# The first expert's output ahead of the router's ranks, with filler products in three idle stretches of TensorE

## The chip, the cores and the metric

The kernel runs on one core of a Trainium2 chip. The metric is the device time of one execution in microseconds (us). Five engines work side by side, each through its own queue of instructions in order, and they wait for each other through semaphores: TensorE (PE; its weight loads are PEld), VectorE (DVE), ScalarE (ACT), GpSimd (POOL) and SyncE (SP, which here issues all DMA transfers). TensorE writes its results into PSUM, eight banks of 128 partitions x 512 fp32 values.

## The reference, cut to what matters

Two layers of a small transformer over 1024 tokens of width 128. Each of the six blocks adds its result to `x`:

```python
x = x + gated_linear_attention(layernorm(x))   # GLA: 4 heads, a state of 32 x 64 per head, gates per step
x = x + cross_attention(layernorm(x), ctx)     # 16 heads
x = x + moe_layer(layernorm(x)) # short attention over 2 positions, then 8 experts
x = x + t5_attention(layernorm(x))             # 16 heads, relative position bias
x = x + similarity_attention(layernorm(x), ctx)
x = x + quantised_ffn(layernorm(x))
```

The change touches the experts and the start of GLA. The experts are

```python
gate = softmax(x @ router.T)                       # [tokens, 8]
top_probs, top_idx = top_k(gate, 2)
h_mid = gelu(einsum('th,ehf->etf', x, moe_w1))     # f = 256
expert_out = einsum('etf,efh->eth', h_mid, moe_w2)
weights = where expert e is among the token's two: its gate, else 0
moe_out = einsum('eth,et->th', expert_out, weights)
```

All eight experts are computed for all tokens, and the weight (0 for six of them) is applied when the output is added up. GLA is a recurrence `S = exp(g) * S + k v; o = q S`, which the kernel works off in chunks of 64 tokens.

## The kernel before, in words

The code is written out by hand: for each engine there is one function that issues its instructions in a fixed order, with explicit waits and increments of semaphores. Nothing is reordered by a scheduler.

**Experts.** Tokens are in two halves of 512. Operands of the fp16 products are split in a high and a low half, and each product is made of three (high x high, high x low, low x high).

- TensorE: the router's product for 8 tiles (L1151, 8 columns each, fp32), then `hidden(e, u)` (L1165): for each of 4 parts j (two blocks of f x two halves of the tokens) 3 products of 512 columns into bank 0, 1, 3 or 4. Part j waits until ScalarE has taken the part of the expert before out of the same bank (`gel_ready`). Then `expert_out(e, u)` (L1178): for each half of the tokens 24 products of 128 columns into bank 5 or 6. It waits for the low halves of the hidden layer (`hid_lo`), the split weights (`w2_split`) and, per half, for `acc_ready`: VectorE has added up what stood in the bank.
- ScalarE: for each part gelu (L752) from the bank into HF and a cast to the high half HID (L747). Its table of functions is loaded when gelu first comes.
- VectorE: the router's softmax (L1736 to L1741), two comparisons of all pairs of experts (L1744, L1745), `hidden_low(0, 0)` (four low halves, L1731), then the ranks from the comparisons (L1749 to L1751), the gate (L1752), and `acc_ready` increased by 2, which releases the first expert's output. Then for each expert the low halves of the next one and `gated_sum(e, u)` (L1762), eight operations that add gate times output to X.
- GpSimd splits the weights in high and low: w1 for expert e + 1 (L462, L464) as soon as the hidden layer of e - 1 is through, w2 as soon as an earlier expert's output is.

TensorE's order is h0, then a loop of 3 turns with h1 o0 h2 o1, h3 o2 h4 o3, h5 o4 h6 o5, then h7 o6 o7 (h for hidden, o for expert_out). Loops are real loops with a branch back.

**Fillers.** `keep_busy(b, n)` (L887) issues n products of `ones` with `ones`, fp32 128 x 128, into columns 256 to 383 of bank b, whose contents nobody reads. One call of the product shows as two records in the trace.

**GLA's start.** TensorE makes V and the gate's input for two tiles (L936), transposes KP (L882, four tiles each when VectorE has written that half of KP, L1528), and begins a loop over 8 tiles, written out: `gla_a` (L950), `gla_kv` (L966), `gla_o` (L977, L984) and `gla_vg` (L991). ScalarE copies the transposed KP (L642) and then V and SG (L654, L655), for which the loop's products wait.

Of the kernel before, what the change touches and what calls it, by code (L numbers as in the profile page):

```python
# [44 lines left out]
NE, FF = 8, 256  # L45
# [60 lines left out]
def build(nc, x, cols, rows, wa, gk2, wb, wc, ctx_rows, cst, spread, of_head, onehot, rel_bias, w1, w2, twqkv, two, out):  # L106
    bias_dram = nc.dram_tensor("bias_rows", [TH, P, NREL], F32, kind="Internal").ap()
    stack = ExitStack()
    with stack:
# [3 lines left out]
        def sem(name):  # L113
            return stack.enter_context(nc.semaphore(name))
# [202 lines left out]
        sm = {n: sem(n) for n in names}  # L317
# [69 lines left out]
        def _(pool):  # L387
# [48 lines left out]
            for c, (_, n) in enumerate(PIECES):  # L436
                m = inhead[0:n, c, :].rearrange("p (h o) -> p h o", o=1).to_broadcast([n, HG, XD])
                gp.tensor_copy(HB[0:n, c, :].rearrange("p (h d) -> p h d", d=XD), m).then_inc(sm["vb_ready"], 1)
# [138 lines left out]
        def _(act):  # L577
# [109 lines left out]
            for i in range(NT):  # L687
                act.wait_ge(sm["px_sub"], i + 1)
                sc.activation(PX[:, i % 2, :, :], PX[:, i % 2, :, :], ACT.Exp, scale=XD ** -0.5).then_inc(sm["px_ready"], 1)
                if i == NT - 1:  # L690
                    rstd_of(2, 0)
                if i == 1:
                    take_yt(1, 1)
                for c, (_, n) in enumerate(PIECES):
                    act.wait_ge(sm["pt_mm"], 3 * i + c + 1)
                    if i >= 2:
                        act.wait_ge(sm["xo_mm"], i - 1)
                    sc.copy(PT[0:n, i % 2, c, :], bank[4 + c % 2][0:n, :]).then_inc(sm["pt_ready"], 1)
                    if i == 0 and c == 1:
                        rstd_of(1, 1)  # L700
                    if i == 1 and c == 1:
                        query_high(1)
# [175 lines left out]
        def _(pe):  # L878
            mm = nc.tensor.matmul

            def tr(out_, in_, n=P):
                return nc.tensor.transpose(out_, in_, ident[0:n, 0:n])  # L882
# [20 lines left out]
            def wA_(name, n):  # L903
                return wA[:, WA[name]:WA[name] + n]

            def wB_(name, n, off=0):
                return wB[:, WB[name] + off:WB[name] + off + n]
# [27 lines left out]
            for t in range(2):  # L935
                mm(bank[6 + t][:, :], YT[:, P * t:P * t + P], wA_("vg", 2 * DV), start=True, stop=True).then_inc(sm["vg_mm"], 1)  # L936
            for g in range(NG):
                pe.wait_ge(sm["kp_ready"], g + 1)
                for t in range(TG):
                    ins = tr(bank[4 + g][:, P * t:P * t + P], KP[:, S * g + P * t:S * g + P * t + P])  # L940
                ins.then_inc(sm["kp_tp"], 1)
# [206 lines left out]
            for i in range(NT):  # L1148
                if i % TG == 0:
                    pe.wait_ge(sm["ln_yt"], 6 + i // TG + 1)  # L1150
                ins = mm(bank[2][:, NE * i:NE * i + NE], YT[:, P * i:P * i + P], wB_("router", NE), start=True, stop=True)  # L1151
            ins.then_inc(sm["rt_mm"], 1)
            pe.wait_ge(sm["h2_ready"], 2)
            pe.wait_ge(sm["ym_ready"], NG)

# [2 lines left out]
            def hidden(e, u):  # L1158

                pe.wait_ge(sm["w1_split"], e * 2 + 2)  # L1160
                for j in range(4):
                    fb, half = j // 2, j % 2
                    pe.wait_ge(sm["gel_ready"], e * 4 + j + 1)
                    for k, (x_part, w_part) in enumerate(PRODUCTS):
                        ins = mm(bank[(0, 1, 3, 4)[j]][:, :], w1p[u][:, w_part, P * fb:P * fb + P],  # L1165
                                 YM[:, x_part, S * half:S * half + S], start=(k == 0), stop=(k == 2))
                    ins.then_inc(sm["hid_mm"], 1)

            def expert_out(e, u):

                pe.wait_ge(sm["w2_split"], e * 2 + 2)
                pe.wait_ge(sm["hid_lo"], e * 4 + 4 + 4)
                for half in range(2):
                    pe.wait_ge(sm["acc_ready"], e * 2 + half + 1)
                    for t in range(TG):
                        for k, (h_part, w_part) in enumerate(PRODUCTS):
                            for fb in range(2):
                                ins = mm(bank[5 + half][:, P * t:P * t + P], HID[u][:, h_part, fb, S * half + P * t:S * half + P * t + P],  # L1178
                                         w2p[u][:, w_part, P * fb:P * fb + P], start=(k == 0 and fb == 0), stop=(k == 2 and fb == 1))
                    ins.then_inc(sm["eo_mm"], 1)  # L1180


            hidden(0, 0)
            with pe.Fori(0, NE // 2 - 1) as i:
                for u in range(2):
                    hidden(i * 2 + u + 1, 1 - u)
                    expert_out(i * 2 + u, u)
            hidden(NE - 1, 1)
            for u in range(2):
                expert_out(NE - 2 + u, u)  # L1190


            pe.wait_ge(sm["wq_ready"], 4)
# [260 lines left out]
        def _(dve):  # L1454
# [126 lines left out]
            def value_blocks():  # L1581
                dve.wait_ge(sm["ld_d"], LD_D)
                dve.wait_ge(sm["vs_mm"], 1)
                for c, (_, n) in enumerate(PIECES):
                    v = bank[c // 2][0:n, 2 * P * (c % 2):2 * P * (c % 2) + 2 * P].rearrange("p (g h d) -> p g h d", h=HG, d=XD)
                    m = inhead[0:n, c, :].rearrange("p (o h e) -> p o h e", o=1, e=1).to_broadcast([n, NG * XH // HG, HG, XD])
                    vv.tensor_tensor(VB[0:n, c, :].rearrange("p (g h d) -> p g h d", h=HG, d=XD), v, m, ALU.mult).then_inc(sm["vb_ready"], 1)
# [132 lines left out]
            for g in range(NG):  # L1720
                c = slice(S * g, S * g + S)
                dve.wait_ge(sm["ym_hi"], g + 1)
                vv.tensor_tensor(YM[:, 1, c], YT[:, c], YM[:, 0, c], ALU.subtract).then_inc(sm["ym_ready"], 1)
            dve.sem_inc(sm["hid_lo"], 4)

            def hidden_low(e, u):
                for j in range(4):
                    fb, half = j // 2, j % 2
                    dve.wait_ge(sm["hid_hi"], e * 4 + j + 1)
                    o = HID[u][:, :, fb, S * half:S * half + S]  # L1730
                    vv.tensor_tensor(o[:, 1, :], HF[:, j, :], o[:, 0, :], ALU.subtract).then_inc(sm["hid_lo"], 1)  # L1731
# [19 lines left out]
            link(vv.tensor_reduce(rank[:, :, :].rearrange("p t e -> p (t e)"), cmpg[:, :, :, :].rearrange("p t a b -> p (t a) b"), AX.X, ALU.add))  # L1751
            link(vv.scalar_tensor_tensor(gate[:, :, :].rearrange("p e t -> p t e"), rank[:, :, :], 2.0, lg[:, :, :], ALU.is_lt, ALU.mult))  # L1752
            dve.wait_ge(sm["xh_ready"], 2)
            dve.sem_inc(sm["acc_ready"], 2)  # L1754

            def gated_sum(e, u, halves=(0, 1)):
                for half in halves:
# [384 lines left out]
```

## Time and profile before

| | us |
|---|---|
| median of 3 plain runs | 499.3 (499.12 to 499.97) |
| the profiled execution as a whole | 501.62 |
| its span, first to last instruction | 499.5 |
| TensorE busy | 444.7 (89% of the span) |
| VectorE busy | 372.1 (74%) |
| ScalarE busy | 286.4 (57%) |
| GpSimd busy | 157.3 (31%) |

The profiled execution is one of its own; its times in the trace count from its first instruction. The page gives busy time by engine, the span in 40 slices of 12.5 us, groups of instructions by line, and the chain of work that ended last. TensorE's clock is granted by the chip at one of two levels, 2.4 GHz (shown as 1.00) or 1.2 GHz (0.50). The experts run from 151 to 207 us, GLA from 8 to 82.

### The profile page before, as it was taken

What the parts mean: (1) busy time and instruction counts of PE and PEld (TensorE: products, weight loads), DVE (VectorE), ACT (ScalarE), POOL (GpSimd) and SP (SyncE); (2) the same over time, 40 slices, a digit from 0 to 9 for tenths busy, and PEclk for the clock granted to TensorE, in tenths of its full rate; (3) what the DMA queues carried; (4) which work ended last, traced back from release to release, by engine and by line L of the source; (5) the groups of instructions that cost most, each with busy time, mean ns of one, the idle gap of its engine ahead of it and who ended that gap; (6) DMA issues with size and microseconds to landing.
All of it is one profiled execution on the core that took longest, in us unless ns stands there. A gap on an engine that the chain in (4) does not pass through costs nothing.

```text
span 499.5 us, 12607 instructions
## 1 busy us (share of the span) xinstructions
PE 444.7 (89%) x4396; PEld 307.7 (62%) x4396; DVE 372.1 (74%) x1005; ACT 286.4 (57%) x618; POOL 157.3 (31%) x398
## 2 busy tenths in 40 slices
PE   3879868888776999489999999999999999999897
PEld 1225455656772777336676666767666767888656
DVE  3746858998677799858787868787878877547666
ACT  3752324664437599258777777777777767313460
POOL 5050011370024365502553455344533433111200
PEclk9959988999997899879999999999999999999999
DMA  7289822600000112100000000000000000000001
GB/s 214 59 98 99 101 25 89 218 24 1 0 2 13 32 53 75 32 1 0 18 18 2 3 16 16 0 0 0 0 0 0 1 1 2 3 2 0 1 0 43
DMA packets 15616, 15.74 MB, mean 32 GB/s; under 512 B 1348, under 2 KB 12859, under 8 KB 15579
## 3 DMA queue, kind: packets, MB, share of 16 engines
q1 hardware_dynamic: 15579, 15.24, 14.8%
q8 instruction: 24, 0.39, 0.3%
q14 instruction: 13, 0.11, 0.1%
HBM read 10.52 MB, written 4.72 MB: 31 GB/s over the span
## 4 chain that ended last, share of the span: by engine, by line
PE 70%; DVE 21%; ACT 5%; issue 3%; DMA 1%; DVEq 0%; SPq 0%; ACTq 0%
PE bank L882 16%; PE bank L1327 11%; PE bank L1278 9%; PE bank L1214 5%; PE bank L1178 3%; PE bank L1165 3%; PE bank L1320 3%; PE bank L1228 3%; PE bank L1210 2%; DVE PX L1627 2%; DVE mx L1625 2%; PE bank L991 2%; PE bank L1439 1%; PE bank L887 1%; DVE stats L1466 1%
## 5 line engine op out<-in xcount | busy, mean ns | idle before, releaser
L796 ACT ACTIVATE SN<-SN,nmx 128x512 f32<-128x512 f32 x128 | 92.8, 725 | 9.4 <-DVE nmx L1827 8.4
L882 PE MATMUL bank<-cs,SN 128*128 128x128 f32 x512 | 67.5, 274 | 1.6
L882 PEld LDWEIGHTS bank<-cs,SN 128*128 128x128 f32 x512 | 57.0, 141 | 17.2 <-issue 11.6
L536 POOL TENSOR_TENSOR CTX<-YT 128x128 f32 (+1 forms) x64 | 29.2, 457 | 117.1 <-DVE YT L1825 117.1
L1278 PE MATMUL bank<-TK,TQ 64*128 64x512 f16 x384 | 52.6, 379 | 0.0
L1812 DVE CUSTOM_DVE_ANT_0 SN<-bank,strip 128x512 f32<-128x512 f32 x64 | 43.2, 675 | 1.3 <-PE bank L1278 1.3
L1827 DVE CUSTOM_DVE_ANT_0 SN<-bank,strip 128x512 f32<-128x512 f32 x64 | 43.5, 680 | 0.0
L1820 DVE COPY PTO<-bank 128x512 f32<-128x512 f32 x32 | 22.1, 691 | 19.7 <-PE bank L1327 19.7
L1820 DVE COPY Z<-bank 128x512 f32<-128x512 f32 x32 | 22.1, 691 | 19.4 <-PE bank L1327 19.4
L1327 PE MATMUL bank<-PTO,TV 128*64 128x128 f32 x512 | 33.4, 273 | 0.0
L1327 PE MATMUL bank<-Z,TV 128*64 128x128 f32 x512 | 33.3, 273 | 0.0
L804 ACT COPY PTO<-bank 128x512 f32<-128x512 f32 x32 | 18.7, 585 | 25.5 <-PE bank L1327 25.5
L804 ACT COPY Z<-bank 128x512 f32<-128x512 f32 x32 | 18.7, 585 | 23.2 <-PE bank L1327 23.2
L1214 PE MATMUL bank<-YP,WP 128*128 128x512 f16 x96 | 28.2, 412 | 2.3 <-DVE YP L1789 1.4
L1731 DVE TENSOR_TENSOR HID<-PT,HID 128x512 f16<-128x512 f32 x32 | 25.8, 846 | 5.7 <-ACT HID L747 4.9
L1178 PE MATMUL bank<-w2p,HID 128*128 128x128 f16 x384 | 24.4, 227 | 6.3 <-DVEq L1754 3.8
L1178 PEld LDWEIGHTS bank<-w2p,HID 128*128 128x128 f16 x384 | 23.2, 102 | 9.2 <-DVEq L1754 4.3
L1825 DVE COPY YT<-bank 128x256 f32<-128x256 f32 x64 | 26.5, 414 | 1.3 <-PE bank L1327 1.3
L1327 PEld LDWEIGHTS bank<-Z,TV 128*64 128x64 f32 x512 | 27.3, 137 | 0.0
L1327 PEld LDWEIGHTS bank<-PTO,TV 128*64 128x64 f32 x512 | 27.3, 137 | 0.0
L1165 PE MATMUL bank<-YM,w1p 128*128 128x512 f16 x96 | 24.7, 414 | 1.3 <-ACTq L737 1.3
L1278 PEld LDWEIGHTS bank<-TK,TQ 64*128 64x128 f16 x384 | 13.5, 94 | 19.2 <-issue 11.1
(306 smaller groups left out, 942.0 us busy)
## 6 DMA issues: line engine op xcount, KB each, us to landing
bias_rows<-biasr SPq DMA_DIRECT2D x1, 4096.0 KB, 44.4
band<-bias_rows SPq DMA_DIRECT2D x1, 3072.0 KB, 12.9
wqkv<-in_twqkv SPq DMA_DIRECT2D x8, 192.0 KB, 2.7
w1s<-in_w SPq DMA_DIRECT2D x8, 128.0 KB, 2.2
w2s<-in_w SPq DMA_DIRECT2D x8, 128.0 KB, 2.1
wB<-in_wb SPq DMA_DIRECT2D x1, 753.0 KB, 6.3
wA<-in_wa SPq DMA_DIRECT2D x1, 520.0 KB, 5.1
X<-in_x SPq DMA_DIRECT2D x2, 256.0 KB, 3.3
```

The costliest lines, as they stand in the source:

```text
L536: gp.tensor_tensor(dst, raw[:, 0:P], raw[:, P:2 * P], ALU.mult).then_inc(sm["ctt_ready"], 1)
L796: sc.activation(p, p, ACT.Exp, bias=nmx[:, r % RING, h:h + 1], scale=-1.0, accum_out=psm[:, r % RING, h:h + 1]).then_inc(sm["exp_ready"], 1)
L804: sc.copy(probs_t(r, 0), bank[4][:, :]).then_inc(sm["pta_ready"], 1)
L882: return nc.tensor.transpose(out_, in_, ident[0:n, 0:n])
L1165: ins = mm(bank[(0, 1, 3, 4)[j]][:, :], w1p[u][:, w_part, P * fb:P * fb + P], YM[:, x_part, S * half:S * half + S], start=(k == 0), stop=( ...
L1178: ins = mm(bank[5 + half][:, P * t:P * t + P], HID[u][:, h_part, fb, S * half + P * t:S * half + P * t + P], w2p[u][:, w_part, P * fb:P * ...
L1214: ins = mm(o[:, :], WP[u][:, w_part, w:w + P], YP[:, x_part, S * g:S * g + S], start=(k == 0), stop=(k == 2))
L1278: ins = mm(bank[2 * (s % 2) + h][:, :], TQ[u][r, q_part, S * b + P * qt:S * b + P * qt + P], TK[u][r, k_part, S * b:S * b + S], start=(k = ...
L1327: ins = mm(bank[6][d, 0:P], TV[u][:, TG * b + kt, d], probs_t(r, h)[:, P * kt:P * kt + P], start=(kt == 0), stop=(kt == TG - 1))
L1812: vv.tensor_tensor_reduce(out=SN[:, r1 % RING, 0, :], in0=bank[2 * (r1 % 2)][:, :], in1=strip[u1][:, 0, c1:c1 + S], scale=-1.0, scalar=3.0 ...
L1820: vv.tensor_copy(probs_t(r, 1), bank[5][:, :]).then_inc(sm["ptb_ready"], 1)
L1827: vv.tensor_tensor_reduce(out=SN[:, r1 % RING, 1, :], in0=bank[2 * (r1 % 2) + 1][:, :], in1=strip[u1][:, 1, c1:c1 + S], scale=-1.0, scalar ...
```

## The change

It does four things.

1. The first expert's output `expert_out(0, 0)` is issued straight behind `hidden(0, 0)` and `hidden(1, 1)`, ahead of the loop; the loop's three turns are now h2 o1 h3 o2, h4 o3 h5 o4, h6 o5 h7 o6, and o7 stands alone behind it.
2. VectorE's increment of `acc_ready` by 2, which lets the first output be written to banks 5 and 6, moves from behind the gate to the end of the experts' input (`YM`). `gated_sum` itself stays where it was on VectorE's queue.
3. Fillers: 5 calls behind the router's products and 9 ahead of the first output, both into bank 7.
4. Fillers in GLA: 4 calls into bank 5 ahead of each of the two waits for KP.

```diff
             for g in range(NG):
+                keep_busy(5, 4)
                 pe.wait_ge(sm["kp_ready"], g + 1)
...
             ins.then_inc(sm["rt_mm"], 1)
+            keep_busy(7, 5)
             pe.wait_ge(sm["h2_ready"], 2)
             pe.wait_ge(sm["ym_ready"], NG)
...
             hidden(0, 0)
+            hidden(1, 1)
+            keep_busy(7, 9)
+            expert_out(0, 0)
             with pe.Fori(0, NE // 2 - 1) as i:
                 for u in range(2):
-                    hidden(i * 2 + u + 1, 1 - u)
-                    expert_out(i * 2 + u, u)
-            hidden(NE - 1, 1)
-            for u in range(2):
-                expert_out(NE - 2 + u, u)
+                    hidden(i * 2 + u + 2, u)
+                    expert_out(i * 2 + u + 1, 1 - u)
+            expert_out(NE - 1, 1)
...
             dve.sem_inc(sm["hid_lo"], 4)
+            dve.sem_inc(sm["acc_ready"], 2)
...
             dve.wait_ge(sm["xh_ready"], 2)
-            dve.sem_inc(sm["acc_ready"], 2)
```

TensorE's order from the router to the first output, before (w1p0 and HID0 belong to expert 0, w1p1 to expert 1; the branch is the loop's entry):

```order
L1151 MATMUL bank<-wB,YT 128x8 x3
L1165 MATMUL bank<-YM,w1p0 128x512 [waits h2_ready,ym_ready,gel_ready,w1_split]
L1165 MATMUL bank<-YM,w1p0 128x512 x2
...
L1184 UNCONDITIONAL_BRANCH
L1184 ISA
L1163 ISA [waits w1_split]
L1165 MATMUL bank<-YM,w1p1 128x512 [waits gel_ready]
...
L1174 REGISTER_ALU [waits hid_lo]
L1178 MATMUL bank<-w2p0,HID0 128x128 [waits acc_ready]
L1178 MATMUL bank<-w2p0,HID0 128x128 x23
```

And after, the same stretch; its lines stand one or two further down in the file:

```order
L1152 MATMUL bank<-wB,YT 128x8 x3
L887 MATMUL bank<-ones 128x128 x5
L1167 MATMUL bank<-YM,w1p0 128x512 [waits h2_ready,ym_ready,gel_ready,w1_split]
L1167 MATMUL bank<-YM,w1p0 128x512 x2
...
L1167 MATMUL bank<-YM,w1p1 128x512 [waits gel_ready,w1_split]
L1167 MATMUL bank<-YM,w1p1 128x512 x2
...
L887 MATMUL bank<-ones 128x128 x9
L1180 MATMUL bank<-w2p0,HID0 128x128 [waits acc_ready,hid_lo,w2_split]
L1180 MATMUL bank<-w2p0,HID0 128x128 x23
...
L1189 UNCONDITIONAL_BRANCH
```

The entry of the loop moved from between hidden(0) and hidden(1) to behind the first output, and two runs of fillers came in. In GLA, TensorE's order around the transposes of KP, before:

```order
L936 MATMUL bank<-wA,YT 128x512
L882 MATMUL bank<-cs,KP 128x128 [waits kp_ready]
L882 MATMUL bank<-cs,KP 128x128 x3
L882 MATMUL bank<-cs,KP 128x128 [waits kp_ready]
L882 MATMUL bank<-cs,KP 128x128 x3
L950 MATMUL bank<-QX,KC 64x256 [waits kp_ready,qx_ready]
```

and after:

```order
L936 MATMUL bank<-wA,YT 128x512
L887 MATMUL bank<-ones 128x128 x4
L882 MATMUL bank<-cs,KP 128x128 [waits kp_ready]
L882 MATMUL bank<-cs,KP 128x128 x3
L887 MATMUL bank<-ones 128x128 x4
L882 MATMUL bank<-cs,KP 128x128 [waits kp_ready]
L882 MATMUL bank<-cs,KP 128x128 x3
```

Four filler calls stand ahead of each wait; nothing else moved.

## Rows read from the trace of the kernel before

**Rows 1.** Page, 40 slices of 12.5 us: granted TensorE clock in tenths

```profile
PEclk9959988999997899879999999999999999999999
```

**Rows 2.** Windows 149.9 to 166.9: busy us by engine, granted clock, DMA share, GB/s

```profile
149.90:151.00 1.10, 0.00 (x0) 0.00 (x0) 0.95 (x3) 0.09 (x1) 0.00 (x0) 0.53 0.00 0
151.00:156.70 5.70, 5.62 (x14) 2.07 (x15) 3.08 (x7) 4.56 (x8) 0.16 (x1) 0.50 0.00 0
...
159.20:163.00 3.80, 0.03 (x2) 0.01 (x1) 3.55 (x5) 2.83 (x6) 3.02 (x3) 1.00 0.24 71
...
163.70:166.90 3.20, 3.20 (x33) 3.20 (x31) 3.06 (x8) 0.00 (x0) 0.00 (x0) 0.50 0.02 5
```

**Rows 3.** Chain of waits, 145 to 206: start us, us, what ended last

```profile
151.08 5.29 PE bank L1165 x12
...
157.53 2.20 DVE HID L1731 x2
...
162.58 0.28 DVE gate L1752
...
163.00 4.48 PE bank L1178 x48
```

**Rows 4.** Timeline of the experts: start us, us, what [idle before, releaser]

```profile
142.36 3.07 PE L887 MATMUL bank<-ones 128*128 128x128 f32 x26
...
151.08 8.14 PE L1165 MATMUL bank<-YM,w1p 128*128 128x512 f16 x24 [1.31 <-ACTq L737]
...
151.30 1.28 ACT L752 ACT_TABLE_LOAD   x1
...
156.54 0.87 POOL L462 TENSOR_TENSOR w1p<-w1s,ones 128x256 f16<-128x256 f32 x1 [11.94 <-PE bank L1165]
...
163.23 2.50 DVE L1731 TENSOR_TENSOR HID<-PT,HID 128x512 f16<-128x512 f32 x4 [0.38 <-DVE gate L1752]
165.65 1.12 DVE L1762 SCALAR_TENSOR_TENSOR X<-bank,gate,X 128x128 f32<-128x128 f32 x4
...
168.94 1.08 ACT L752 ACTIVATE PT<-bank 128x512 f32<-128x512 f32 x2
...
169.91 2.84 PE L1178 MATMUL bank<-w2p,HID 128*128 128x128 f16 x48
...
171.41 0.62 ACT L752 ACTIVATE PT<-bank 128x512 f32<-128x512 f32 x1
171.90 1.15 ACT L747 CAST HID<-PT 128x512 f16<-128x512 f32 x2
...
172.59 2.75 PE L1165 MATMUL bank<-YM,w1p 128*128 128x512 f16 x12
...
175.37 2.85 PE L1178 MATMUL bank<-w2p,HID 128*128 128x128 f16 x48
```

**Rows 5.** Timeline of GLA's start, TensorE alone

```profile
25.88 0.66 PE L882 MATMUL bank<-cs,KP 128*128 128x128 f32 x4 [2.27 <-DVE KP L1528]
...
28.83 1.12 PE L882 MATMUL bank<-cs,KP 128*128 128x128 f32 x4 [2.29 <-DVE KP L1528]
...
31.19 2.08 PE L991 MATMUL bank<-wA,YT 128*128 128x512 f32 x2 [0.19 <-ACT SG L655]
...
33.20 1.23 PE L966 MATMUL bank<-V,KPT 64*128 64x256 f32 x4
...
39.01 0.70 PE L966 MATMUL bank<-V,KPT 64*128 64x256 f32 x4
...
39.64 1.13 PE L991 MATMUL bank<-wA,YT 128*128 128x512 f32 x2
...
42.89 0.70 PE L966 MATMUL bank<-V,KPT 64*128 64x256 f32 x4
```

**Rows 6.** Windows in GLA's start, and one before the experts

```profile
27.20:30.40 3.20, 1.57 (x8) 1.01 (x8) 1.58 (x2) 2.54 (x4) 2.59 (x4) 0.50 0.90 99
...
139.00:142.00 3.00, 1.29 (x9) 1.06 (x10) 2.80 (x12) 0.65 (x2) 1.27 (x1) 1.00 0.02 5
```

## The prediction

> **What bounds the kernel now.** I read four views in this order. The clock line of the 40 slices [rows 1] shows the two places where TensorE runs far below full speed: slice 3 (25 to 37.5 us) and slices 12 and 13 (150 to 175 us). Both lie in stages that the change touches. The windows around the second place [rows 2] show how it comes about: TensorE is busy with products of 8 columns (the router), stands idle from 149.9 to 151, and the granted clock falls from 1.00 to 0.50 (2.4 to 1.2 GHz); it is 0.50 while the first expert's hidden layer runs, comes back, TensorE then stands idle from 159.2 to 163.0, and the first expert's output runs at 0.50 again. The chain of waits [rows 3] says who ends last there: TensorE's twelve slow products of `hidden(0)`, VectorE's low halves of expert 0 until 159.73, VectorE's ranks and gate until 162.86, and then the 48 products of `expert_out(0)` from 163.00 in 4.48 us. These waited for `acc_ready`, which VectorE gives only behind the gate, although their operands were whole at 159.73. The timeline [rows 4] has the durations of the same work at full clock: 2.84 us for 48 output products and 2.75 for 12 hidden ones. From 169.91 on TensorE is close to back to back: output of expert 1 at 169.91, hidden(3) at 172.59, output of expert 2 at 175.37, a period of 5.46 us with about 0.4 us of waiting in it. So what counts is how early this pipeline gets going, that is when `expert_out(1)` starts (now 169.91).
>
> **The output ahead of the ranks.** The work and its order on TensorE stay h0, h1, o0, h2, o1, ... o7; the loop is only cut elsewhere. What is new is that o0 waits for the low halves of expert 0 alone. I follow each engine from 151.08, where hidden(0) starts; that start doesn't move, as it is released by ScalarE, and the five new products fit in the idle stretch ahead of it: one call is two records, 26 records take 3.07 us [rows 4], so a record takes 0.118 us and ten take 1.2, against the 1.31 us that are free [rows 4].
>
> ScalarE: its table load ends at 152.58 [rows 4]. At full clock it then runs its eight operations for one expert without a hole, 168.94 to 173.05, 4.11 us [rows 4]. Expert 0's last high half is then there at 152.58 + 4.11 = 156.7. VectorE needs 1.10 us for one low half while GpSimd splits weights (two in 2.20 us, rows 3) and 0.63 while it doesn't (four in 2.50, rows 4): last low half at 157.8 at the latest, 1.9 us sooner than 159.73. This holds if the clock stays up during hidden(0); I take that, since the router's products are now followed at once by five full ones (rival C is the other case).
>
> VectorE: ranks and gate take 162.86 - 159.73 = 3.13 us, so they end at 160.95. The low halves of expert 1 begin 0.37 us later, as now (163.23 against 162.86), at 161.3. Uncontended they take 2.50. But the end of o0 now falls in here and releases GpSimd's split of w2 for expert 2, two operations of some 0.9 us, as in the first split row of [rows 4]; by the 1.10 against 0.63 us above that adds up to 2 x 0.47 = 0.9 us. Then the first half of the gated sum, 1.12 us [rows 4], and o1 may start: 161.3 + 2.5 + 1.1 = 164.9 without contention, 165.8 with. I take 165.4.
> The Trainium skill, page "SBUF — State Buffer", section "Who interferes with whom", says more than these rows do: the later of the two operations is fully blocked until the other ends. By that two low halves could each lose a whole 0.9 us, o1 would start at 166.7 and the gain be 1.3 us less; the row of 1.10 us speaks for about half a block each.
>
> TensorE: hidden(1)'s last three products follow expert 0's last gelu, which by [rows 4] comes 3.1 us after the first one begins (152.58 + 3.1 = 155.7); three take 0.7: 156.4. Nine filler calls are 18 x 0.118 = 2.1 us: 158.5. By then the low halves (157.8) are whole, so the fillers cost o0 0.7 us, but nothing at its far end: o0 takes 2.84 (161.3), h2 2.75 (164.0), and o1 still waits for VectorE until 165.4. The fillers are covered by 1.4 us; were VectorE faster by more than that, they would show. GpSimd's weight splits and the weight DMAs are released earlier by the same amount and have their results ready.
>
> So o1 moves from 169.91 to 165.4, by **4.5 us** (4.0 to 5.0). After it TensorE's own 5.3 us an expert set the pace on both sides, so I carry 4.5 to the end: everything behind this stage hangs on it, and nothing behind it waits for a transfer that doesn't move with it.
>
> **The fillers in GLA's two gaps.** TensorE waits 2.27 us for KP's first half and again about as long for the second [rows 5]. Four calls are 8 x 0.118 = 0.94 us at full clock and 1.9 at half, so they fit in both gaps and delay nothing. Without them the clock is at 0.50 by 27.2 [rows 6] and stays there for nearly all of slice 3, to 37.5 us [rows 1]. The prices [rows 5]: the four transposes 1.12 against 0.66 us; the two records of a 128x512 product 2.08 against 1.13; one turn of the GLA loop 39.01 - 33.20 = 5.81 us against 42.89 - 39.01 = 3.88. If the clock is held all through, the sum is 0.46 + 0.95 + 1.93 = 3.3 us, all on the path. If it isn't held, the sum is 0. Nearest row for holding is 139 to 142 us [rows 6]: there TensorE was busy 1.29 us of 3.00, in pieces between filler runs, and the clock stayed at 1.00. Here 1.3 us of idleness are still left ahead of each set of transposes, and behind the second set TensorE waits for ScalarE again, so I expect a fall put off rather than avoided in most executions. I take **0.5 us**, the transposes at full clock, passed on through ScalarE's copy to the rest; the ends are 0 and 3.3.
> The Trainium skill, page "TensorE: Matmul & The Clock Gate", section "Part 4: PE-mode transpose", speaks against the fillers here: transposes don't count as TensorE work as products do. By it the term is 0 and the sum 0.5 us less; the rows have the transposes themselves at either speed, which doesn't decide it.
>
> **The sum.** Against the profiled execution: span 499.5 - 4.5 - 0.5 = 494.5 us; that execution took 501.62 as a whole, 2.1 more than its span. The median of the plain runs is 499.3, so the forecast is 499.3 - 5.0 = **494.3 us**. Less than 0.2% (1.0 us) can't be told from no change here.
>
> **Rivals.**
> A (forecast, 0.52): as summed, own range 493.3 to 495.3.
> B (0.12): the clock is held all through GLA's start; 4.5 + 3.3 = 7.8 us, 491.5. For it: the row at 139 us. Against it: the three waits that remain.
> C (0.20): the clock falls ahead of hidden(0) all the same, since the router's sixteen narrow products still stand there, and GLA gives nothing. Then the low halves of expert 0 stay at 159.73, the gate at 162.86, and o1 comes at 165.65 + 1.12 + some 0.6 of contention = 167.4: 2.5 us, 496.8. For it: the fall came within half a microsecond of idleness [rows 2]. Against it: the idle stretch is now filled.
> D (0.08): the loop gives a part back, because VectorE and GpSimd, no longer ahead of TensorE, set its period. An expert costs VectorE 2.5 to 3.7 us of low halves and 2.24 of sums, 4.7 to 5.9, against TensorE's 5.46; 0.4 us more a turn over six turns are 2.4: 2.6 us left, 496.7.
> E (0.03): the two effects vanish behind something I don't see; 499.3.
> F (0.05, slower): the loop starts at another place and TensorE has to fetch code at its entry, its two ways back and its exit. Now hidden(3) follows such a branch at 172.59 directly behind the 48 products from 169.91, with no hole. It decides from 5.0/4 = 1.3 us a crossing on; at 2 us it is 8.0 - 5.0 = 3 us slower, 502.3.
> The Trainium skill, page "Runtime: NRT & Kernel Launch", section "Instruction fetch mechanics", has this rule: a taken branch to a target that isn't at hand stalls for a fetch. The trace shows no such stall at the same loop, so F gets no more.
>
> **Numbers.** The range takes in A, B, D and nearly all of C: 491.4 to 496.8. Chances: faster A + B + C + D = 0.92, within 0.2% 0.03, slower 0.05.
>
> **What would show it.** Windows: clock 1.00 through 150 to 157 us (C: 0.50). TensorE's waits: the one of 3.8 us for VectorE's `acc_ready` is gone, and a shorter one of 1 to 2 us stands ahead of o1. The 48 products of o0 take 2.8, not 4.5 us, and start 4 to 5 us sooner, ahead of the ranks. From o1 to o2 about 5.3 us as before (D: 5.7 and more). GLA: transposes at 0.66 us, and the start of the second turn of its loop tells A (0.5 sooner) from B (3.3). Wrong would be: low halves of expert 0 after 159 us, low halves of expert 1 above 3.5 us, or holes at the branches.

## The result

| | us |
|---|---|
| before, median of 20 runs | 500.95 (499.12 to 502.76) |
| changed, median of 20 runs | 498.78 (497.24 to 502.19) |
| ratio | 0.9958, 95% interval 0.9943 to 0.9972 |
| traced execution of the changed kernel: time, span | 497.24, 495.1 |

The changed kernel is faster by 2.1 us (1.4 to 2.9). The forecast was a gain of 5.0 us and a time of 494.3, range 491.4 to 496.8: the measured time lies above the range. The two traced executions are 4.4 us apart, twice as far as the medians. So two questions stand: where the 4.4 us of this pair come from, and why the typical pair has only half.

The pages' clock lines, of the changed kernel and of a second trace of it (`after_again`, below), stand against [rows 1] (slices of 12.4 us, the first begins at 0):

```profile
PEclk9999869998989999699999999999999999999999
```

```profile
PEclk9999968998999899789999999999999999999999
```

The dip at GLA's start (25 to 37 us before) is gone in both, but between 50 and 87 us, in the later part of GLA, the dip is deeper than before's at that place. The dips of the experts' stage (150 to 175 us) are gone in the first trace, which has a new one just ahead of it (136 to 148 us), and partly back in the second (161 to 173 us).

TensorE at GLA's start, changed kernel, timeline; against [rows 5]:

```profile
22.31 1.05 PE L887 MATMUL bank<-ones 128*128 128x128 f32 x8
24.75 0.66 PE L882 MATMUL bank<-cs,KP 128*128 128x128 f32 x4 [1.38 <-DVE KP L1531]
25.24 1.06 PE L887 MATMUL bank<-ones 128*128 128x128 f32 x8
27.70 0.66 PE L882 MATMUL bank<-cs,KP 128*128 128x128 f32 x4 [1.40 <-DVE KP L1531]
...
29.60 1.13 PE L992 MATMUL bank<-wA,YT 128*128 128x512 f32 x2 [0.66 <-ACT SG L655]
30.65 0.70 PE L967 MATMUL bank<-V,KPT 64*128 64x256 f32 x4
...
34.53 0.70 PE L967 MATMUL bank<-V,KPT 64*128 64x256 f32 x4
```

The fillers take 1.05 us of waits of 2.3, the transposes are at 0.66 us, and from the second transposes to the second turn of the loop it is 34.53 - 27.70 = 6.83 us against 39.01 - 28.83 = 10.18: 3.35 us, what rival B had priced. (A further 1.13 us of the pair's difference here stand ahead of all fillers, at 21 us, and are no effect of the change.) Then the other side of it: the windows of the changed kernel in GLA's later part and behind (columns as in [rows 2]), and one line of its timeline:

```profile
59.10:65.80 6.70, 6.70 (x27) 5.96 (x26) 0.74 (x2) 1.07 (x2) 0.00 (x0) 0.50 0.69 79
...
69.40:76.00 6.60, 5.12 (x22) 3.08 (x26) 4.18 (x7) 1.88 (x5) 0.00 (x0) 0.50 0.00 0
141.00:144.30 3.30, 3.30 (x17) 3.30 (x17) 3.05 (x14) 0.55 (x3) 1.27 (x1) 0.50 0.01 2
```

```profile
140.94 4.70 PE L887 MATMUL bank<-ones 128*128 128x128 f32 x26
```

In the two windows of GLA the clock is at its lower level for 13 us. In the first trace of before it was so for about half as long. The lead over before was 4.47 us at the end of GLA's loop, 2.8 at its first residual, 2.2 at the second, 1.4 at 140 us and 0.2 at hidden(0). The last step is the third window: 26 filler records, which both kernels have there, take 4.70 us at the lower clock against 3.07 before [rows 4].

The experts' stage, changed kernel, timeline; against [rows 3] and [rows 4]:

```profile
150.86 5.49 PE L1167 MATMUL bank<-YM,w1p 128*128 128x512 f16 x24
...
154.07 4.06 DVE L1735 TENSOR_TENSOR HID<-PT,HID 128x512 f16<-128x512 f32 x4 [1.05 <-ACT HID L747]
...
156.18 2.17 PE L887 MATMUL bank<-ones 128*128 128x128 f32 x18
...
158.23 2.84 PE L1180 MATMUL bank<-w2p,HID 128*128 128x128 f16 x48
...
160.91 2.75 PE L1167 MATMUL bank<-YM,w1p 128*128 128x512 f16 x12
160.99 0.28 DVE L1756 SCALAR_TENSOR_TENSOR gate<-rank,lg 128x64 f32<-128x64 f32 x1
161.15 0.61 POOL L462 TENSOR_TENSOR w2p<-w2s,ones 128x256 f16<-128x256 f32 x1 [1.47 <-PE bank L1180]
161.52 3.49 DVE L1735 TENSOR_TENSOR HID<-PT,HID 128x512 f16<-128x512 f32 x4 [0.26 <-DVE gate L1756]
161.85 1.00 POOL L464 TENSOR_TENSOR w2p<-w2s,w2p 128x256 f16<-128x256 f32 x1
...
163.85 0.61 POOL L462 TENSOR_TENSOR w1p<-w1s,ones 128x256 f16<-128x256 f32 x1 [1.01 <-PE bank L1167]
164.54 1.00 POOL L464 TENSOR_TENSOR w1p<-w1s,w1p 128x256 f16<-128x256 f32 x1
...
166.10 2.85 PE L1180 MATMUL bank<-w2p,HID 128*128 128x128 f16 x48 [2.44 <-DVE X L1765]
```

The hidden layers of two experts take 5.49 us, not 8.14. The first output starts at 158.23, ahead of the gate (161.27), and takes 2.84 us, not 4.48. Expert 1's output starts 15.24 us behind h0, against 169.91 - 151.08 = 18.83 before: 3.6 us. It now waits 2.44 us for VectorE. From o1 to o7 the pace is the old one, 198.14 - 166.10 = 32.0 us against 32.2. So the 4.4 us of this pair are the 0.2 us of lead left at hidden(0), these 3.6, 0.2 from o1 to o7, and some 0.4 behind o7.

### The profile page after: what moved, and what is told of

Same layout as the page of the kernel before. It is cut to its first block, busy times and chain, and to the rows that moved or that the text cites. A ratio compares the mean times of both kernels' runs of the same rounds, so it can differ in the third digit from the quotient of the medians.

```text
span 495.1 us, 12696 instructions
## 1 busy us (share of the span) xinstructions
PE 444.9 (90%) x4440; PEld 314.5 (64%) x4440; DVE 372.7 (75%) x1005; ACT 286.1 (58%) x618; POOL 158.8 (32%) x398
## 3 DMA queue, kind: packets, MB, share of 16 engines
q1 hardware_dynamic: 15579, 15.24, 15.0%
## 4 chain that ended last, share of the span: by engine, by line
PE 68%; DVE 22%; ACT 5%; issue 4%; DMA 1%; DVEq 0%; ACTq 0%; SPq 0%
PE bank L882 16%; PE bank L1330 11%; PE bank L1281 9%; PE bank L1217 5%; PE bank L1323 3%; PE bank L1231 3%; PE bank L1180 3%; PE bank L1213 2%; DVE PX L1630 2%; DVE mx L1628 2%; PE bank L1167 2%; PE bank L1442 1%; DVE HID L1735 1%; DVE stats L1469 1%; PE bank L992 1%
## 5 line engine op out<-in xcount | busy, mean ns | idle before, releaser
L1330 PE MATMUL bank<-PTO,TV 128*64 128x128 f32 x512 | 33.4, 273 | 0.0
L887 PE MATMUL bank<-ones 128*128 128x128 f32 x204 | 29.4, 299 | 0.0
L1217 PE MATMUL bank<-YP,WP 128*128 128x512 f16 x96 | 27.1, 399 | 2.3 <-DVE YP L1792 1.4
L1180 PE MATMUL bank<-w2p,HID 128*128 128x128 f16 x384 | 24.4, 227 | 4.9 <-DVE X L1765 4.9
L887 PEld LDWEIGHTS bank<-ones 128*128 128x128 f32 x204 | 27.5, 213 | 1.6 <-issue 1.4
```

Of the source, the lines that this page charges most:

```text
L887: mm(bank[b][:, 2 * P:3 * P], ones[:, :], ones[:, :], start=True, stop=True)
L1217: ins = mm(o[:, :], WP[u][:, w_part, w:w + P], YP[:, x_part, S * g:S * g + S], start=(k == 0), stop=(k == 2))
L1330: ins = mm(bank[6][d, 0:P], TV[u][:, TG * b + kt, d], probs_t(r, h)[:, P * kt:P * kt + P], start=(kt == 0), stop=(kt == TG - 1))
```

## The experiments

Twelve runs, in three batches, each batch with its own runs of before (medians 501.1, 501.0 and 501.2 us). The stages below are read from the traces as differences of start times: A from the end of KP (L1528) to the second turn of GLA's loop, B from the end of GLA's loop (the products of its last tile but one) to GLA's second residual, C from the router's `lg` (L1737) to o1, D from o1 to o7. Low clock in a stage lengthens it. A further stage, E, from GLA's second residual to `lg`, is told below the table.

| kernel | median | ratio (95%) | A | B | C | D |
|---|---|---|---|---|---|---|
| before, first trace | 500.95 | | 10.2 | 23.9 | 19.2 | 32.2 |
| before_again | 500.64 | 0.9997 (0.9978 to 1.0017) | 8.3 | 25.1 | 18.8 | 32.2 |
| gla_fill_only | 500.75 | 0.9994 (0.9979 to 1.0010) | 6.9 | 26.1 | 18.2 | 32.2 |
| order_no_fill | 498.74 | 0.9954 (0.9940 to 0.9969) | 8.6 | 25.4 | 17.1 | 32.0 |
| experts_only | 499.53 | 0.9966 (0.9952 to 0.9980) | 8.5 | 25.3 | 15.7 | 33.7 |
| changed, first trace | 498.78 | 0.9958 (0.9943 to 0.9972) | 6.9 | 26.1 | 15.7 | 32.0 |
| after_again | 498.14 | 0.9949 (0.9932 to 0.9966) | 6.9 | 26.1 | 15.7 | 33.7 |
| no_five | 497.50 | 0.9928 (0.9903 to 0.9953) | 6.9 | 26.2 | 15.7 | 33.6 |
| no_nine | 499.58 | 0.9963 (0.9943 to 0.9983) | 8.5 | 26.1 | 15.7 | 33.7 |
| pool_later | 498.52 | 0.9941 (0.9917 to 0.9965) | 8.5 | 26.1 | 14.7 | 33.6 |
| peel_fill | 497.00 | 0.9927 (0.9904 to 0.9949) | 8.4 | 24.4 | 15.8 | 32.0 |
| gla_more_fill | 494.81 | 0.9886 (0.9862 to 0.9910) | 6.9 | 21.4 | 15.7 | 32.0 |
| best | 494.52 | 0.9897 (0.9863 to 0.9931) | 6.9 | 21.4 | 14.8 | 33.4 |
| best_two | 494.37 | 0.9877 (0.9844 to 0.9910) | 9.9 | 21.4 | 15.8 | 32.0 |

E is 69.1 us in both traces of before and in order_no_fill and 69.7 in experts_only. In the ten traces with fillers at GLA's start it is 69.1 to 72.2, with a mean of 70.5 us. By these traces the fillers shift falls of the clock into this stage too.

**before_again.** The kernel before, unchanged.

> The kernel before once more, for a second trace of it. Theory M (an execution's time hangs on where the falls of the clock stand in it; the three runs that the forecast started from were at the short end): the falls stand elsewhere than in the first trace, GLA's second turn starts 33.5 to 39.5 us after the start, and the median is 500.5 to 501.5, not 499.3. Rival (the first trace is typical in its falls, the spread has another source): the same falls to within 1 us, relative to KP.

Its timeline at GLA's start:

```profile
27.95 1.11 PE L882 MATMUL bank<-cs,KP 128*128 128x128 f32 x4 [2.11 <-DVE KP L1528]
...
30.30 2.03 PE L991 MATMUL bank<-wA,YT 128*128 128x512 f32 x2 [0.18 <-ACT SG L655]
32.26 0.70 PE L966 MATMUL bank<-V,KPT 64*128 64x256 f32 x4
32.89 1.12 PE L991 MATMUL bank<-wA,YT 128*128 128x512 f32 x2
```

The clock is back after the loop's first slow product; in the first trace it came back a whole turn later [rows 5]. Stage A is 8.3 us here, and 8.5 and 8.6 in the two other kernels that have no fillers in it. So the first trace's 10.2 was at the long end, and of the 3.35 us that the fillers seem to win there about 1.5 are left against the three others. In B it is the other way round: 23.9 in the first trace, 25.1 to 25.4 in the others without GLA's fillers. Its windows in the experts' stage show another pattern again:

```profile
149.50:154.50 5.00, 5.00 (x23) 2.08 (x23) 3.77 (x7) 4.86 (x10) 2.06 (x3) 1.00 0.00 0
158.50:165.20 6.70, 5.24 (x49) 5.24 (x50) 4.87 (x11) 0.58 (x2) 0.00 (x0) 0.50 0.03 11
```

Here hidden(0) ran at full clock without any filler, and the first output all at half. Theory M stands: the falls are elsewhere, the second turn starts at 36.14 us, the median is 500.64, and the 499.3 of the three first runs was the short end of a spread of 3.6 us.

**gla_fill_only.** Before, with this alone:

```diff
             for g in range(NG):
+                keep_busy(5, 4)
                 pe.wait_ge(sm["kp_ready"], g + 1)
```

> The kernel before with nothing but the fillers ahead of KP's two transposes. Theory T (the full clock that they buy at GLA's start is given back, at least in part, by falls of the clock later in GLA, and by how much depends on where these fall in an execution): the second turn of GLA's loop starts some 3 to 4.5 us sooner in the trace, but the first residual of GLA only 1 to 3 us sooner, and the time is 0.3 to 1.5 us shorter. Rival R1 (what is gained at the start is kept): 3.3 us shorter. Rival R2 (all is given back): no difference beyond 0.3 us.

Median 0.35 us less than before, inside the interval. A is 6.9 us, 1.4 to 3.3 less than in the two traces of before; B is 26.1, 1.0 to 2.2 more; and E is 71.2, 2.0 more. The fillers do what they should at their place, and the clock then is low in two stretches of the next stage,

```profile
59.40:66.00 6.60, 6.60 (x28) 5.86 (x26) 0.69 (x2) 1.07 (x2) 0.00 (x0) 0.50 0.69 78
69.70:76.30 6.60, 5.18 (x22) 3.13 (x26) 4.13 (x7) 1.94 (x5) 0.00 (x0) 0.50 0.00 0
```

where in before_again it was low for 6.7 and 3.3 us. Beside before_again, whose KP ends at the same time, this trace is 1.4 us ahead at the second turn, 0.3 ahead at the second residual and 1.8 behind at `lg`. R1 falls; between T and R2 the interval can't decide, since 0.35 us is the edge of both: all or nearly all is given back.

**order_no_fill.** The new order and the early `acc_ready`, no filler at all.

> The changed order and the early acc_ready, with no filler anywhere. Theory O (the order carries the gain: the first output no longer waits for the ranks): out(1) starts within 1 us of where it does with fillers, 1 to 3 us shorter than before. Rival F (the fillers carry it, through the clock in hidden(0) and the first output): hidden(0) runs at 0.50, its low halves end 1.2 us or more later, and no more than 1 us of the gain is left.

Its timeline, TensorE, then VectorE:

```profile
150.96 8.15 PE L1165 MATMUL bank<-YM,w1p 128*128 128x512 f16 x24 [1.31 <-ACTq L737]
159.71 2.84 PE L1178 MATMUL bank<-w2p,HID 128*128 128x128 f16 x48 [0.60 <-POOL w2p L462]
...
167.59 2.85 PE L1178 MATMUL bank<-w2p,HID 128*128 128x128 f16 x48 [2.45 <-DVE X L1762]
```

```profile
159.53 1.16 DVE L1750 TENSOR_TENSOR cmpe<-cmpe,cs 128x512 f32<-128x512 f32 x1
...
163.00 3.50 DVE L1732 TENSOR_TENSOR HID<-PT,HID 128x512 f16<-128x512 f32 x4 [0.26 <-DVE gate L1753]
```

This is rival C's course of events, with the fillers left out: hidden(0) slow, the low halves done at 159.6, as before. (They end last ahead of the output. The view names GpSimd's `w2p`, but that line splits the weights of expert 1.) o1 starts at 167.59 (C had 167.4), 2.2 us sooner behind h0, and the median is 2.4 us below before. The order alone carries a gain as large as the changed kernel's, as theory O has it, though o1 comes 1.4 us later behind h0 than with fillers, not within 1 us. Rival F's slow hidden(0) is there, with the low halves 1.4 us later, but not its loss: it had left no more than 1 us. The first output also escapes the half clock, since the idle stretch of 3.8 us ahead of it is gone.

**experts_only.** The changed kernel without GLA's fillers (the diff of gla_fill_only undone).

> The changed kernel without GLA's fillers. Theory T: expert 1's output starts 3.6 us sooner after hidden(0) than in the kernel before, as in the first pair of traces; since in other executions the kernel before loses less at its slow products, the time is 1 to 3 us shorter. Rival R1 (the experts' part is worth its 3.6 us in each execution): 3.6 us shorter. Rival R2 (the experts' part gives the little, GLA's the rest): under 1 us.

o1 is 1.4 us sooner behind `lg` than without fillers (15.7 against 17.1), but D is 33.7 against 32.0, and the median 499.53 isn't below that of order_no_fill. o1 stands 15.25 us behind h0, 3.6 less than in the first trace, and the median is 1.6 us below before: theory T's 1 to 3 us, and neither R1's 3.6 nor R2's less than 1.

**after_again.** The changed kernel once more.

> The changed kernel once more, beside the three others. Theory T: 1.5 to 3 us shorter than before as in the result, and a trace in which the falls of the clock stand elsewhere than in the first one; its second GLA turn may then start later than 34.5 us. Rival R1 (each execution gains the 4.4 us of the first pair of traces, and the medians hide it): over 4 us shorter.

3.0 us below its before; R1 falls. Its second GLA turn comes as soon behind KP as in the first trace (A is 6.9 us); it starts at 35.05 us only because KP ends 0.5 us later. What differs is this, timeline and windows at o1:

```profile
165.04 4.48 PE L1180 MATMUL bank<-w2p,HID 128*128 128x128 f16 x48 [2.44 <-DVE X L1765]
169.36 2.75 PE L1167 MATMUL bank<-YM,w1p 128*128 128x512 f16 x12
```

```profile
163.00:165.00 2.00, 0.00 (x0) 0.00 (x0) 2.00 (x6) 2.00 (x5) 1.40 (x2) 1.00 0.40 120
165.80:169.10 3.30, 3.30 (x35) 3.30 (x33) 3.30 (x8) 0.94 (x2) 0.00 (x0) 0.50 0.00 0
```

TensorE stands idle 2.44 us ahead of o1, the clock falls, and o1 takes 4.48 us instead of 2.85. With the 1.4 us that the fillers win ahead of it, this is what experts_only showed too. It happened in four of the seven traces that have this wait of 2.4 us (experts_only, after_again, no_five, no_nine; not in the first trace, in order_no_fill and in gla_more_fill).

**no_five, no_nine.** The changed kernel without one of the two filler runs of the experts' stage.

> The changed kernel without the five calls behind the router's products. Theory H (they keep the clock up in hidden(0), and this is worth what ScalarE and VectorE then gain): hidden(0) at 0.50 in the trace, expert 0's last low half 1.0 to 1.7 us later behind h0 than the 7.3 us of the changed kernel, o1 as much later, median 0.5 to 1.5 us longer than the changed kernel's. Rival (the slow first products also spare the pipeline the fall of the clock ahead of o1, since less idleness is left there; the trace of order_no_fill had no fall at 160 to 170): no difference.

> The changed kernel without the nine calls ahead of the first output. By the trace of the changed kernel the nine end 0.1 us behind the last low half of expert 0, so the output can't start sooner: same time within 0.5 us if the clock stays up, or 0.5 to 1.5 us longer if the stretch without them lets it fall at expert 0's output. Rival (they delay the output and so the pipeline): 0.3 us or more shorter.

Neither decides much. In its trace no_five ran at full clock through hidden(0) (as before_again did), so its stage C is the changed kernel's; its median is 0.6 to 1.3 us lower than the changed kernel's two medians, with intervals that overlap. That speaks against theory H, which had the median 0.5 to 1.5 us longer, though the trace doesn't show its case, a slow hidden(0). In no_nine TensorE stands idle for 1.9 us ahead of the first output. The view of waits names GpSimd's w2p, but that work is for expert 1 and ends at 158.82 us, and the last low half of expert 0 at 159.37, 0.1 us ahead of the output. C is the same 15.7 us, so the nine calls cover an idle stretch and don't delay o1; its median is 0.8 to 1.4 us higher, with intervals that overlap. What the two runs of fillers are worth one by one stays open; with both together (experts_only) the median is 0.8 us longer than without (order_no_fill), with intervals that overlap.

**pool_later.** GpSimd's split waits longer:

```diff
                     pool.wait_ge(sm["eo_mm"], e * 2 - 2 + 4)
+                    pool.wait_ge(sm["acc_ready"], e * 2 - 1)
                     split_weights("w2", e, 1 - k)
```

> The changed kernel; GpSimd's split of w2 for expert e also waits until the first half of expert e-2 has been added up, so that it no longer falls beside VectorE's low halves of expert 1. Theory P (these low halves are slow because GpSimd works beside them: 3.5 us for four against 2.5): they take 2.5 to 3.0 us, expert 1's output starts 0.5 to 1 us sooner behind hidden(0) than in the changed kernel (15.2 us there), and the time is 0.3 to 1 us shorter than the changed kernel's. Rival: they stay at 3.5 us (something else is in the way), or the later split makes the output of expert 2 wait, and nothing is gained.

VectorE's timeline in it, and TensorE's in the loop:

```profile
164.71 2.50 DVE L1736 TENSOR_TENSOR HID<-PT,HID 128x512 f16<-128x512 f32 x4 [0.26 <-DVE gate L1757]
```

```profile
174.02 2.85 PE L1181 MATMUL bank<-w2p,HID 128*128 128x128 f16 x48 [0.28 <-DVE X L1766]
...
179.84 2.85 PE L1181 MATMUL bank<-w2p,HID 128*128 128x128 f16 x48 [0.37 <-DVE X L1766]
...
185.57 2.85 PE L1181 MATMUL bank<-w2p,HID 128*128 128x128 f16 x48 [0.28 <-DVE X L1766]
```

Both halves of the expectation came true. The four low halves take 2.50 us instead of 3.49, so GpSimd's work beside them was what they lost 1.0 us to, and C is 14.7, not 15.7. The edit keeps two splits away: that of w2, and that of w1 behind it in GpSimd's order. But in the loop this later pair stands beside the low halves of the next experts (3.7 to 3.8 us for four): the period grows from 5.3 to 5.8 us, D from 32.0 to 33.6, and more than the gain is given back. (The traced execution was a long one, 502.61 us, so its stages count here and not its total.) No gain.

**peel_fill.** Against the new wait ahead of o1:

```diff
             expert_out(0, 0)
-            with pe.Fori(0, NE // 2 - 1) as i:
+            hidden(2, 0)
+            keep_busy(7, 8)
+            expert_out(1, 1)
+            with pe.Fori(0, NE // 2 - 2) as i:
                 for u in range(2):
-                    hidden(i * 2 + u + 2, u)
-                    expert_out(i * 2 + u + 1, 1 - u)
-            expert_out(NE - 1, 1)
+                    hidden(i * 2 + u + 3, 1 - u)
+                    expert_out(i * 2 + u + 2, u)
+            hidden(NE - 1, 1)
+            for u in range(2):
+                expert_out(NE - 2 + u, u)
```

> The changed kernel with hidden(2) and the output of expert 1 ahead of the loop as well, and eight filler calls between them, in TensorE's new wait of 2.4 us. Theory W (this new wait makes the clock fall in part of the executions, which costs hidden(3) and expert 1's output some 1.6 us, as in the trace of after_again and of experts_only): no fall between 160 and 175 us, h3 17.9 us behind h0 and not 19.6, and a median 0.3 to 1.2 us shorter than the changed kernel's. Rival: the fall there is rare or the fillers delay the output; no difference, or up to 0.3 us longer.

```profile
165.60 1.95 PE L887 MATMUL bank<-ones 128*128 128x128 f32 x16
168.30 2.84 PE L1180 MATMUL bank<-w2p,HID 128*128 128x128 f16 x48 [0.76 <-DVE X L1770]
```

h3 comes 18.0 us behind h0, D is 32.0, and o1 starts when it did. 497.0 us, 1.1 to 1.8 below the changed kernel's two medians, with intervals that overlap. That is what theory W expects, but it isn't shown: three of the seven traces without these fillers had no fall there either.

**gla_more_fill.** Against the falls in GLA's later part:

```diff
                 if i == NT - 1:
+                    keep_busy(7, 6)
                     gla_t(0)
...
+            keep_busy(7, 7)
             norm_half(1, Y, 0)
             queries(0)
```

> The changed kernel with six more filler calls ahead of the wait for GLA's gated output (TensorE idle 1.9 us) and seven ahead of the second norm's transposes (idle 2.4 us), where the clock falls in the traces of the changed kernel. Theory T (the 3.3 us won at GLA's start are given back by these falls): the clock stays at 1.00 through 57 to 76 us in the trace, GLA's first residual comes at 63 to 64 us and not at 66, the second 1.5 to 3 us sooner than 79.5, and the median is 1.5 to 3 us shorter than the changed kernel's. Rival (the stage hangs on VectorE and ScalarE there): the clock holds, the residuals don't move by more than 0.5 us.

Timeline and windows of this kernel, against the 59 to 76 us of the changed one above:

```profile
56.83 1.60 PE L887 MATMUL bank<-ones 128*128 128x128 f32 x12
58.83 1.09 PE L882 MATMUL bank<-cs,OB 128*128 128x128 f32 x8 [0.40 <-DVE OB L1584]
59.76 1.46 PE L1016 MATMUL bank<-VX,spr 77*103 77x256 f32 x6
61.18 2.02 PE L1008 MATMUL bank<-wA,V 128*128 128x128 f32 x16
```

```profile
56.00:60.00 4.00, 3.60 (x28) 2.83 (x25) 3.85 (x8) 0.42 (x2) 0.00 (x0) 1.00 0.90 98
60.00:66.00 6.00, 6.00 (x47) 5.05 (x46) 2.78 (x13) 1.92 (x5) 1.27 (x1) 1.00 0.67 76
66.00:70.00 4.00, 2.16 (x10) 0.91 (x8) 3.63 (x8) 1.22 (x4) 0.00 (x0) 1.00 0.00 0
70.00:76.00 6.00, 4.19 (x48) 3.16 (x48) 4.97 (x8) 2.60 (x4) 0.41 (x1) 1.00 0.00 0
```

Full clock all through, B 21.4 us instead of 26.1, and 494.81 us: 3.3 to 4.0 below the changed kernel, with an interval clear of its two, and more than the 1.5 to 3 expected. So the stage is TensorE's, and the falls in it cost 4.7 us. Of these, 0.7 to 2.2 us are what the traces with the first fillers alone have more than those without any in GLA: that part of theory T, the gain given back here, is shown. The other 2.5 to 4.0 us these falls had cost without the first fillers too. No run has the thirteen later calls without the eight first ones, so whether the first are needed stays open.

**best, best_two.** All three edits, and the two that helped (without GpSimd's wait).

> All three edits together. If P, W and T hold and add up: 2.5 to 4.5 us shorter than the changed kernel, 493.5 to 496.5 us. If none of them holds: the changed kernel's time, 498.1 to 498.8.

> The two edits that helped, together: GLA's thirteen further fillers, and the first two outputs ahead of the loop with fillers between; GpSimd as in the changed kernel. If they add up (3.7 and 1.5 us beyond the changed kernel): 493 to 494.5 us, and a loop period of 5.3 us from o1 to o5, not 5.6 as where GpSimd's split was put off. Rival (once the clock holds through GLA the fall ahead of o1 becomes rare by itself): 494.5 to 495, no better than gla_more_fill.

494.52 and 494.37 us, no different from gla_more_fill alone (494.81): the edits don't add up. The trace of best_two also shows a limit of GLA's first fillers: with them in place its clock fell all the same behind the second transposes,

```profile
28.74 0.66 PE L882 MATMUL bank<-cs,KP 128*128 128x128 f32 x4 [1.40 <-DVE KP L1538]
...
30.64 2.07 PE L992 MATMUL bank<-wA,YT 128*128 128x512 f32 x2 [0.66 <-ACT SG L655]
```

and A was 9.9 us. Among the ten traces with these fillers A is 6.9 in six, 8.4 to 8.5 in three (no_nine, pool_later, peel_fill) and 9.9 in this one. The kernel to keep is the changed one with the edit of gla_more_fill, some 6 us below before (ratio 0.9886, 0.9862 to 0.9910); best_two's further edit has no gain of its own that these runs show.

## Why the prediction was wrong

Two steps failed: carrying the gain at o1 undiminished to the end, and the base that the gain was taken from. Three terms were off in size: the low halves of expert 0 and of expert 1, and GLA.

- **What bounds, and that o0 need not wait for the ranks: right.** order_no_fill has 2.4 us from this alone.
- **ScalarE at its own pace behind a full clock: right.** Gelus 152.38 to 155.47, predicted 3.1 us.
- **Low halves of expert 0: 0.5 us too early.** I had their end 6.7 us behind h0; it came 7.3 behind (158.13), four in 4.06 us: all four stood beside GpSimd's splits, not only the last.
- **Low halves of expert 1: the kind of cost right, the value taken too low.** I took the middle between 2.5 and 3.4 us, without a reason for the middle; measured 3.49, and 2.50 with GpSimd away. That this is so close to my upper end is luck in part: I had only w2's two operations there, and they cost about 0.6 us (the first two low halves take 0.79 and 1.15). The other 0.4 us are lost beside w1's split for expert 3, which hidden(2) releases at 163.85 us (the last low half takes 1.10). The full block that the Trainium skill's page "SBUF — State Buffer", section "Who interferes with whom", gives for the later of two operations (here 0.9 us for each of two low halves) doesn't show: the largest loss of one is 0.47 us.
- **o1: 4.5 us forecast, 3.6 measured in the first pair.** The missing 0.9 are these two lines, 0.5 and 0.5 us. The first trace of before was at the long end here too: C is 19.2, 18.8 and 18.2 us in the three traces with the old order (before, before_again, gla_fill_only), so against 15.7 the gain is 2.5 to 3.6, 3.0 on the mean.
- **"After it TensorE's own 5.3 us an expert set the pace on both sides, so I carry 4.5 to the end": the step that failed in the experts' stage.** I had worked out that TensorE would wait at o1 (1.4 us; it was 2.4), and called this cover for the fillers. I didn't ask what this new idle stretch does to the clock, although [rows 2] had shown a fall after just such stretches. The fall costs 1.6 us and came in four of the seven traces with this wait. An estimate from the traces: 3.0 us at o1, less 4/7 of 1.6, leave 2.1, against 2.1 measured.
- **GLA 0.5 us: near in size, wrong in reasoning.** gla_fill_only is at 0.35 us, which can't be told from 0. But at its place the effect in that trace is 1.4 us and up, and it is lost again, at 59 to 76 us and in stage E. On the means of the traces, the fillers at GLA's start shorten A by 1.2 us and, without the later ones, lengthen B by 0.9 and E by 1.3. "A fall put off" was literally it; I had not looked where it would be put off to. The 3.3 us of rival B came from a first trace that was at the long end in that stage, and the row that spoke for it (clock 1.00 from 139 to 142 us) was a sample as well: in the changed kernel's trace the clock is at 0.50 from 141 us on.
- **The base: the second failing step.** I took 501.62 as 2.1 us "more than its span" and 499.3 as the median to subtract from. All later traced executions are 2.0 to 2.2 us above their span too, so that execution was simply one of 501.6 us, among runs of 499.1 to 502.8. Three runs fixed the median at 499.3; twenty put it at 500.95. This moved the forecast by 1.65 us. It is not the whole miss: shifted by it the range ends at 498.45, still 0.3 us short of 498.78.
- **Rival C was nearest:** its gain of 2.5 us stands beside 2.4 in order_no_fill, by C's own mechanism, and 2.1 in the changed kernel. There it is luck: hidden(0) ran at full clock in both traces. I gave C 0.20.
- **The transposes** of the Trainium skill's page "TensorE: Matmul & The Clock Gate", section "Part 4: PE-mode transpose": in the changed kernel the clock stayed at 1.00 from fillers over transposes to the loop. The transposes themselves take 0.66 us at the full clock and 1.12 at the lower one [rows 5]. The runs don't separate whether they help to hold it.
- **Rival D didn't act in the changed kernel** (5.3 us from o1 to o2), but it did in pool_later, at 5.7 to 5.8 us.
- **Rival F: no hole at the loop's branches** in any trace; D is 32.2 us with the loop at its old place and, where no fall is in it, 32.0 with the loop at the changed kernel's or at peel_fill's.

## What to carry to other kernels

A filler or an earlier start that keeps TensorE's clock up moves the idle time, and the clock may then fall at the next wait: follow the lead from stage to stage to the end, and fill the waits that the gain itself opens. Where a clock falls at different places in each execution, a single trace of before is a sample: compare stages over several traces, and take neither a median of three nor a trace's own loss as the base.

## What I had not expected of the hardware

One and the same program differs by 3.6 us between executions (499.12 to 502.76), and its two traces show a good part of their difference as stretches at 1.2 GHz that stand elsewhere each time: stage A takes 8.3 or 10.2 us, the first output 5.30 or 4.48 us, hidden(0) with hidden(1) 5.48 or 8.14. Apart from that, the products of L936 begin anywhere from 20.5 to 22.2 us; why wasn't looked into. In before_again TensorE stood idle for 5.05 us ahead of the slow output:

```profile
159.96 5.30 PE L1178 MATMUL bank<-w2p,HID 128*128 128x128 f16 x48 [5.05 <-DVEq L1754]
```

And GpSimd's splits beside four operations of VectorE (fp32 in, fp16 out, 128x512) cost VectorE 1.0 us (3.49 against 2.50), and GpSimd loses as well: its second w2 operation takes 1.00 us beside them and 0.67 in pool_later, without them.
